# Attention value products cut into two column halves, and a reordered expert loop, in a fused attention and mixture-of-experts kernel

## The chip, the cores and the metric

The kernel runs on one core of a Trainium2 chip. TensorE (PE in the profile) multiplies matrices and writes to PSUM; VectorE (DVE), ScalarE (ACT) and GpSimd (POOL) do the rest, and SyncE (SP) issues most of the DMAs. The metric is the time of one execution on the device in microseconds (us), median of several runs. All arithmetic that matters here is in fp32.

## The reference

Two layers follow each other on an input of 4 sequences of 1024 tokens with 128 channels.

```python
x = x + layernorm(attention(layernorm(x)))        # 16 heads of 8 channels, rotary, causal
x = x + layernorm(ffn(layernorm(x)))
# attention: softmax(q @ k.T / sqrt(8) [+ causal]) @ v, then @ W_proj + b_proj
# ffn(x):
x = x + attention2(layernorm(x) * g + b)          # 16 heads of 8 channels, not causal
hn2 = layernorm(x) * g2 + b2
idx = argmax(hn2 @ gate_w + gate_b)               # one of 8 experts for each token
mid = relu(hn2 @ w1[idx] + b1[idx])               # 128 -> 512
y = mid @ w2[idx] + b2[idx]                       # 512 -> 128
return x + y
```

## The kernel before, in words

The work runs in three stages.

The first stage is the causal attention, the second the attention that is not causal. Each takes the four sequences one by one; while one sequence is attended, the next is prepared (norms, projections, rotary) and the one before is finished. A sequence is worked through in 4 groups of 4 heads, and a group in steps. A step is one block of 128 keys against one half (512) of the queries, for the group's 4 heads: 16 steps in a group that is not causal, 12 in a causal one, where the blocks on the diagonal are only 512, 384, 256 and 128 queries wide. A group's steps are 8 for each half of the queries (causal: 4 and 8), and at the end of a half ScalarE copies the sums out of the PSUM tile OB (line 670, `close`).

In a step TensorE makes four score matmuls (line 648, `stb<-QALL,KALL`, 64 of the array's 128 rows).
Beside this run the maxima of the next group, which the scores need as their shift. A unit of it is one head and 128 queries against all keys they may see: two matmuls of up to 512 keys (line 552, `slot<-KALL,QALL`, on the other 64 rows, so that a score and a unit's matmul can run at once), then one VectorE reduction over the whole slot (line 773, in causal groups line 769). There are two slots in PSUM, and the matmuls of a unit wait until VectorE has finished the unit two before it (`wait_slot_free`). A planner, `plan`, lays 32 units and the side work (norms, projections, transposes) over a group's steps, two units a step on average, three where causal steps are long.

The order on TensorE is fixed by the loop over a step's heads j: score j, then a half of an item of the plan (item 0 at j = 0 and 1, item 1 at j = 2 and 3), and at j = 2 the burst of the step before the last; further items come after the loop. `select` on GpSimd zeroes the upper triangle of a diagonal block (line 878, semaphore `masked`).

The third stage is the experts. Tokens are sorted by expert with scatters of GpSimd (line 1071) while weights are loaded (`w_loads`), then 40 slots of 128 tokens go through a software pipeline, `pipeline`, in which each engine has its stages with a lag in slots. TensorE transposes a slot (`turn`, pX), multiplies by w1 (`hidden`, pH, line 1250) and by w2 (`back`, pY, line 1260). VectorE copies the expert's weights (`fetch`, line 1148), adds biases and residuals and makes the last norm; GpSimd makes the inverse deviation (`inverse`, lines 1190 and 1193) and scatters the rows to the output (`send`, line 1202); SyncE loads the next use of one of the 10 buffers XS once its scatter has landed.

## Time and profile before

| | |
|---|---|
| median of 3 runs | 2105.77 us (2094.37 to 2119.68) |
| the profiled execution | 2109.31 us, its span 2107.6 us |
| mean granted TensorE clock | 0.805 of full speed |
| TensorE matmul, VectorE, ScalarE, GpSimd busy | 80%, 59%, 47%, 20% of the span |
| first stage, from 106 us to 908 us | 802 us |
| second stage, from 908 us to 1880 us | 972 us |
| sorting and loading, then 40 expert slots | 1921 to 1976 us, then 1983 to 2098 us |

Times in rows are us from the span's start. A row of the time line gives start, duration, engine, line, operation and tiles; in brackets stands how long the engine was idle before it and what released it. PE rows overlap, because matmuls are pipelined: the distance between two starts is what a matmul costs the queue. PEld is the weight load.

### The profile page before, as it was taken

Reading aid. Unit: us, or ns where it says so; the run is one execution under the profiler, and the core shown is the slowest. Engines: PE = TensorE matmul, PEld = TensorE weight load, DVE = VectorE, ACT = ScalarE, POOL = GpSimd, SP = SyncE. Lnnn points to the kernel's source line nnn. Section 1 sums busy time; section 2 is a strip of 40 time slices with the busy share of each in tenths; the row PEclk is TensorE's granted clock in tenths of the full one; section 3 lists DMA queues with packets and bytes.
Section 4 is the critical chain, followed back from the end, with each engine's and each line's share of the span. In section 5 each row is a group of like instructions: output and inputs, shape, how many; then the busy total and the mean of one; then the engine's idle time right before and its main releaser. Section 6 shows DMA issues by size and latency. Waiting matters only on the chain. (4 is left out here: it accounts for less than half of the span.)

```text
span 2107.6 us, 25489 instructions
## 1 busy us (share of the span) xinstructions
PE 1678.6 (80%) x8428; PEld 732.8 (35%) x8428; DVE 1236.7 (59%) x2490; ACT 995.2 (47%) x2142; POOL 421.5 (20%) x676
## 2 busy tenths in 40 slices
PE   2688888788888888878888888888888888862398
PEld 1333333333333333323223233222332333311398
DVE  6655555555555545676766666676667666603265
ACT  0145543454445444455666555665556665650143
POOL 3022113211321222112000121001110002003476
PEclk8577657675768576789999998997889998985699
DMA  3314232323222432242314232121322321116631
GB/s 108 69 33 115 65 83 65 94 66 84 76 84 55 104 91 61 51 94 77 136 49 140 67 101 60 45 66 46 101 61 51 69 60 35 29 49 177 223 89 54
DMA packets 64323, 167.69 MB, mean 80 GB/s; under 512 B 8085, under 2 KB 40088, under 8 KB 59816
## 3 DMA queue, kind: packets, MB, share of 16 engines
q1 hardware_dynamic: 60872, 157.70, 28.1%
q0 software_dynamic: 3328, 8.41, 1.1%
q8 instruction: 69, 1.13, 0.2%
q14 instruction: 54, 0.44, 0.1%
HBM read 113.64 MB, written 59.28 MB: 82 GB/s over the span
## 5 line engine op out<-in xcount | busy, mean ns | idle before, releaser
L726 ACT ACTIVATE PT<-stb 128x512 f32<-128x512 f32 (+3 forms) x1792 | 879.5, 553 | 814.2 <-PE stb L648 810.0
L552 PE MATMUL slot<-KALL,QALL 64*128 64x512 f32 (+3 forms) x1792 | 755.7, 499 | 209.0 <-DVE NM L773 87.2
L773 DVE TENSOR_REDUCE NM<-slot 128x1 f32<-128x1024 f32 x512 | 604.7, 1219 | 302.6 <-PE slot L552 302.2
L648 PE MATMUL stb<-QALL,KALL 64*128 64x512 f32 (+3 forms) x1792 | 736.7, 494 | 54.7 <-ACT PT L726 39.7
L769 DVE CUSTOM_DVE_ANT_0 JUNK<-slot,TRI 128x128 bf16<-128x128 f32 (+7 forms) x512 | 372.8, 755 | 315.5 <-PE slot L552 314.7
L648 PEld LDWEIGHTS stb<-QALL,KALL 64*128 64x128 f32 x1792 | 343.3, 221 | 615.4 <-ACT PT L726 389.1
L624 PE MATMUL OB<-PT,VG 128*9 128x512 f32 (+3 forms) x3584 | 517.2, 656 | 1.6 <-POOL PT L878 1.6
L552 PEld LDWEIGHTS slot<-KALL,QALL 64*128 64x128 f32 x1792 | 351.1, 223 | 397.1 <-issue 279.2
L878 POOL TENSOR_SCALAR_AFFINE_SELECT PT<-PT 128x512 f32<-128x512 f32 x128 | 81.5, 636 | 607.0 <-ACT PT L726 603.6
L870 POOL TENSOR_SCALAR NMP<-NM 128x16 bf16<-128x16 f32 x64 | 13.0, 203 | 696.3 <-DVE NM L773 646.7
L624 PEld LDWEIGHTS OB<-PT,VG 128*9 128x9 f32 x3584 | 54.8, 90 | 132.9 <-ACT PT L726 85.0
L1250 PE MATMUL pH<-XTS,WS 128*128 128x128 f32 x320 | 81.2, 399 | 0.0
L1250 PEld LDWEIGHTS pH<-XTS,WS 128*128 128x128 f32 x320 | 77.7, 327 | 0.2 <-ACT XTS L1216 0.2
L1225 ACT ACTIVATE MID<-pH,WS 128x128 f32<-128x128 f32 x160 | 45.6, 368 | 62.1 <-PE pH L1250 62.1
L579 PE MATMUL slot<-XT,CONST 128*128 128x512 f32 x96 | 58.5, 745 | 8.2 <-DVE NM L769 7.1
L1148 DVE COPY WS<-W 128x1156 f32 x40 | 29.8, 746 | 48.6 <-issue 48.6
L670 ACT COPY OT<-OB 128x512 f32<-128x512 f32 x64 | 37.5, 586 | 41.8 <-PE OB L624 41.0
L1239 PE MATMUL pX<-CONST,XS 128*128 128x128 f32 x40 | 11.5, 286 | 56.4 <-DMA XS<-sorted_scratch 56.4
L1202 POOL DMA_INDIRECT out_dram<-YS,XS x40 | 48.0, 1199 | 7.5 <-issue 7.5
L598 PE MATMUL slot<-CONST,NUM 128*128 128x128 f32 x128 | 23.0, 353 | 30.6 <-DVE NUM L786 17.5
L1216 ACT COPY XTS<-pX 128x128 f32<-128x128 f32 x40 | 11.2, 280 | 69.5 <-PE pX L1239 69.5
L1260 PE MATMUL pY<-WS,MID 128*128 128x128 f32 x320 | 42.4, 276 | 0.3 <-ACT MID L1225 0.3
(111 smaller groups left out, 832.2 us busy)
## 6 DMA issues: line engine op xcount, KB each, us to landing
KALL<-k_scratch SPq DMA_DIRECT2D x128, 256.0 KB
QALL<-q_scratch SPq DMA_DIRECT2D x128, 256.0 KB
heads_scratch<-OT SPq DMA_DIRECT2D x32, 512.0 KB, 11.8
q_scratch<-parts SPq DMA_DIRECT2D x32, 256.0 KB, 4.1
k_scratch<-kparts SPq DMA_DIRECT2D x8, 1024.0 KB, 12.3
sorted_scratch<-in_no_token SPq DMA_DIRECT2D x8, 962.5 KB
XS<-sorted_scratch SPq DMA_DIRECT2D x40, 192.5 KB, 2.4
NUM<-heads_scratch SPq DMA_DIRECT2D x8, 512.0 KB, 5.0
```

What stands on the lines that cost most here:

```text
L552: last = nc.tensor.matmul(slot(it)[:, c:e], w, KALL[HIGH:HIGH + ROWS, g % 2, j, c:e], start=True, stop=True)
L579: last = nc.tensor.matmul(o[:, c:c + HALF], wgt[f"{name}{prep}"], XT[:, c:c + HALF], start=True, stop=True)
L624: last = nc.tensor.matmul(OB[32 * j:32 * j + D + 1, off:HALF], VG[g][:, kt, j, :], PT[:, n % DEPTH, j, off:HALF], start=(kt == 0), stop=(k ...
L648: nc.tensor.matmul(stb[:, m % 3, off:HALF], KALL[LOW:LOW + ROWS, g % 2, j, kt * P:(kt + 1) * P], QALL[LOW:LOW + ROWS, g % 2, half, j, off: ...
L726: nc.scalar.activation(PT[:, n % DEPTH, j, off:HALF], stb[:, m % 3, off:HALF], ACT.Exp, scale=SCALE).then_inc(exp_done, 1)
L769: emptied(nc.vector.tensor_tensor_reduce(out=JUNK[:, slot_of(it) % 2, 0:keys], in0=slot(it)[:, 0:keys], in1=TRI[:, T - keys:T], scale=-1.0 ...
L773: emptied(nc.vector.tensor_reduce(NM[:, half, at:at + 1], slot(it)[:, 0:keys], AX.X, ALU.max, negate=True), it)
L878: nc.gpsimd.affine_select(own, own, [[0, HG], [1, P]], ALU.is_ge, 0.0, base=0, channel_multiplier=-1).then_inc(masked, 1)
L1202: nc.gpsimd.indirect_dma_start(out=out_rows, out_offset=bass.IndirectOffsetOnAxis(ap=XS[:, u, 3 * C:].bitcast(U32), axis=0), in_=YS[:, u, ...
L1225: last = nc.scalar.activation(MID[:, u % 2, f * P:(f + 1) * P], pH[:, u % 2, f * P:(f + 1) * P], ACT.Relu, bias=WS[:, u % DEEP, at:at + 1])
L1250: last = nc.tensor.matmul(pH[:, u % 2, f * P:(f + 1) * P], w_f, XTS[:, u % 2, :], start=True, stop=True)
L1260: last = nc.tensor.matmul(pY[:, u % 2, 0:C], MID[:, u % 2, f * P:(f + 1) * P], WS[:, u % DEEP, F + f * C:F + (f + 1) * C], start=(f == 0), ...
```

## The change

In the attention stages `weigh` gets a second argument. Part 0 works on the columns up to 256, part 1 on those from 256; a part that has no columns (part 0 of the diagonal blocks 256 and 128 wide) issues no matmul. At j = 1 TensorE now issues part 1 of the step before the last, at j = 3 part 0 of the step before. The waits (exponents, mask, OB copied out, values ready) stand in part 0, the start flag is set only by part 0 of the first block, and part 1 signals. ScalarE closes a half at j = 1 instead of j = 2.

In the experts w1 is used in contiguous blocks of 128 columns instead of every fourth column, w2's rows are loaded in the matching order, b1 is loaded as one [32, 128] tile and transposed by TensorE. The inverse is made for two slots at once, `norm` and `finish` come at lag 5 instead of 4, and the scatters go out in pairs at lag 5.

```diff
@@ -239,7 +239,7 @@
         mv = sb("mv", [P, max(NT, PER), 2])
         rstd = sb("rstd", [P, max(NT, PER)])
         halfneg = sb("halfneg", [P, NT])
-        epsilon = sb("epsilon", [P, 1])
+        epsilon = sb("epsilon", [P, 2])
         LG = sb("LG", [P, NT, E])
         top = sb("top", [P, NT, 8])
         pos8 = sb("pos8", [P, NT, 8], U32)
@@ -253,8 +253,8 @@
         s_init = sem("s_init")
         vg_set = sem("vg_set")
         s_tokens = [sem(f"s_tokens{b}") for b in range(B)]
-        s_before, s_sorted, w_in, counted, placed = (
-            sem(n) for n in ("s_before", "s_sorted", "w_in", "counted", "placed"))
+        s_before, s_sorted, w_in, counted, placed, b1_in, b1_turned, b1_set = (
+            sem(n) for n in ("s_before", "s_sorted", "w_in", "counted", "placed", "b1_in", "b1_turned", "b1_set"))
         s_cleared = sem("s_cleared")
 
 
@@ -607,24 +607,30 @@
                         elif not part:
                             {"turn": do_turn, "side": do_side}[it[0]](it)
 
-                    def weigh(n):
+                    def weigh(n, part):
 
                         g, half, kt, off, diag, last_kt, chunk = steps[n]
-                        pe.wait_ge(exp_done, HG * (n + 1))
-                        if diag:
-
-                            pe.wait_ge(masked, sum(x[4] for x in steps[:n + 1]))
-                        if kt == 0 and chunk >= 1:
-
-                            pe.wait_ge(o_evacuated, chunk)
-                        if chunk == 2 * (G - 1) and kt == 0:
-
-                            pe.wait_ge(vg_done, 1)
+                        left, right = (off, HALF // 2) if part == 0 else (max(off, HALF // 2), HALF)
+                        if part == 0:
+
+                            pe.wait_ge(exp_done, HG * (n + 1))
+                            if diag:
+
+                                pe.wait_ge(masked, sum(x[4] for x in steps[:n + 1]))
+                            if kt == 0 and chunk >= 1:
+
+                                pe.wait_ge(o_evacuated, chunk)
+                            if chunk == 2 * (G - 1) and kt == 0:
+
+                                pe.wait_ge(vg_done, 1)
+                        if left >= right:
+                            return
                         for j in range(HG):
-                            last = nc.tensor.matmul(OB[32 * j:32 * j + D + 1, off:HALF], VG[g][:, kt, j, :],
-                                                    PT[:, n % DEPTH, j, off:HALF], start=(kt == 0),
+                            last = nc.tensor.matmul(OB[32 * j:32 * j + D + 1, left:right], VG[g][:, kt, j, :],
+                                                    PT[:, n % DEPTH, j, left:right], start=(kt == 0 and part == 0),
                                                     stop=(kt == last_kt), skip_group_check=True)
-                        last.then_inc(av_done, 1)
+                        if part:
+                            last.then_inc(av_done, 1)
 
                     steps = [step for step, _ in ticks if step is not None]
                     n = 0
@@ -650,14 +656,17 @@
                                              start=True, stop=True).then_inc(st_full, 1)
                             if j // 2 < len(mine):
                                 item(mine[j // 2], j % 2)
-                            if j == 2 and n >= 2:
-                                weigh(n - 2)
+                            if j == 1 and n >= 2:
+                                weigh(n - 2, 1)
+                            if j == 3 and n >= 1:
+                                weigh(n - 1, 0)
                         for it in mine[2:]:
                             item(it)
                         n += 1
                     if n:
-                        weigh(n - 2)
-                        weigh(n - 1)
+                        weigh(n - 2, 1)
+                        weigh(n - 1, 0)
+                        weigh(n - 1, 1)
 
                 @block.scalar
                 def _(act):
@@ -725,9 +734,9 @@
                                 act.wait_ge(av_done, n - DEPTH + 1)
                             nc.scalar.activation(PT[:, n % DEPTH, j, off:HALF], stb[:, m % 3, off:HALF], ACT.Exp,
                                                  scale=SCALE).then_inc(exp_done, 1)
+                            if j == 1 and n >= 2:
+                                close(n - 2)
                             if j == 2:
-                                if n >= 2:
-                                    close(n - 2)
                                 empty_slots(items)
                         n += 1
                     if n:
@@ -990,16 +999,19 @@
         pR = moe.enter_context(nc.psum_tensor("pR", [P, 2, HALF], F32))
 
         w_loads = [(W[:, :, 0:F], w1.rearrange("e c f -> c e f"))]
-        w_loads += [(W[:, e, F:2 * F].rearrange("p (f c) -> p f c", f=NF), w2[e].rearrange("(p f) c -> p f c", f=NF))
+        w_loads += [(W[:, e, F:2 * F].rearrange("p (f c) -> p f c", f=NF), w2[e].rearrange("(f p) c -> p f c", f=NF))
                     for e in range(E)]
         w_loads += [(W[:, :, 2 * F:2 * F + C], b2.unsqueeze(0).to_broadcast([P, E, C]))]
-        w_loads += [(W[:, e, 2 * F + C:WIDE], b1[e].rearrange("(p f) -> p f", f=NF)) for e in range(E)]
+        B1T = sb("B1T", [E * NF, P], F32, moe)
+        turned_once = ExitStack()
+        pB = turned_once.enter_context(nc.psum_tensor("pB", [P, HALF], F32))
 
         with nc.Block() as block:
             @block.sync
             def _(sp):
                 sp.dma_start(BF[:], before).then_inc(s_before, 16)
                 sp.dma_start(IDS[:], token_ids).then_inc(s_before, 16)
+                sp.dma_start(B1T[:], b1.rearrange("e (f p) -> (e f) p", p=P)).then_inc(b1_in, 16)
                 for b in range(B):
                     for n, src in enumerate((hn_d, xa_d, x1_d)):
                         sp.dma_start(TOK[:, b * NT:(b + 1) * NT, n * C:(n + 1) * C], src[b])\
@@ -1014,6 +1026,14 @@
                 for n in range(2):
                     nc.tensor.matmul(pR[:, n, 0:B * NT * E], BF[:, n, :], OH[:].rearrange("p b te -> p (b te)"),
                                      start=True, stop=True).then_inc(counted, 1)
+                pe.wait_ge(b1_in, 16)
+                nc.tensor.transpose(pB[:, 0:E * NF], B1T[:], idf[0:E * NF, 0:E * NF]).then_inc(b1_turned, 1)
+
+            @block.scalar
+            def _(act):
+                act.wait_ge(b1_turned, 1)
+                nc.scalar.copy(W[:, :, 2 * F + C:WIDE], pB[:, 0:E * NF].rearrange("p (e f) -> p e f", f=NF))\
+                    .then_inc(b1_set, 1)
 
             @block.vector
             def _(dve):
@@ -1074,6 +1094,7 @@
                 pool.wait_ge(s_sorted, 16 * B * NT)
         end_iteration()
 
+        turned_once.close()
         slot_mem = ExitStack()
         XS = sb("XS", [P, PER, ROW], F32, slot_mem)
         XTS = sb("XTS", [P, 2, P], F32, slot_mem)
@@ -1179,32 +1200,36 @@
                     nc.vector.tensor_tensor(YS[:, u, :], YS[:, u, :], XS[:, u, 2 * C:3 * C], ALU.add)\
                         .then_inc(finished, 1)
 
-                pipeline(dve, [(add, 3), (bias, 1), (stats, 3), (fetch, 0), (grouped_in, 3), (norm, 4),
-                               (aggregate, 3), (finish, 4)], look_up)
+                pipeline(dve, [(add, 3), (bias, 1), (stats, 3), (fetch, 0), (grouped_in, 3), (norm, 5),
+                               (aggregate, 3), (finish, 5)], look_up)
 
             @block.gpsimd
             def _(pool):
                 def inverse(i, u, first):
 
+                    if u % 2 == 0:
+                        return
+                    pair = slice(u - 1, u + 1)
                     pool.wait_ge(measured, i * PER + u + 1)
-                    nc.gpsimd.tensor_tensor(rstd[:, u:u + 1], mv[:, u, 1:2], epsilon[:], ALU.add)\
-                        .then_inc(eps_added, 1)
+                    nc.gpsimd.tensor_tensor(rstd[:, pair], mv[:, pair, 1], epsilon[:], ALU.add).then_inc(eps_added, 2)
                     pool.wait_ge(eps_added, i * PER + u + 1)
-                    nc.gpsimd.tensor_tensor(rstd[:, u:u + 1], rstd[:, u:u + 1], halfneg[:, 0:1], ALU.pow)\
-                        .then_inc(inverted, 1)
+                    nc.gpsimd.tensor_tensor(rstd[:, pair], rstd[:, pair], halfneg[:, 0:2], ALU.pow)\
+                        .then_inc(inverted, 2)
 
                 def finished_in(i, u, first):
 
-                    pool.wait_ge(finished, i * PER + u + 1)
+                    if u % 2:
+                        pool.wait_ge(finished, i * PER + u + 1)
 
                 def send(i, u, first):
 
-                    nc.gpsimd.indirect_dma_start(
-                        out=out_rows, out_offset=bass.IndirectOffsetOnAxis(ap=XS[:, u, 3 * C:].bitcast(U32), axis=0),
-                        in_=YS[:, u, :], in_offset=None, bounds_check=B * T - 1, oob_is_err=False)\
-                        .then_inc(rows_out[u], 16)
-
-                pipeline(pool, [(finished_in, 4), (inverse, 3), (send, 4)])
+                    for v in (u - 1, u) if u % 2 else ():
+                        nc.gpsimd.indirect_dma_start(
+                            out=out_rows, out_offset=bass.IndirectOffsetOnAxis(ap=XS[:, v, 3 * C:].bitcast(U32), axis=0),
+                            in_=YS[:, v, :], in_offset=None, bounds_check=B * T - 1, oob_is_err=False)\
+                            .then_inc(rows_out[v], 16)
+
+                pipeline(pool, [(finished_in, 5), (inverse, 3), (send, 5)])
 
             @block.scalar
             def _(act):
@@ -1246,7 +1271,7 @@
                         pe.wait_ge(h_done, i * PER + u - 1)
                     for f in range(NF):
 
-                        w_f = WS[:, u % DEEP, 0:F].rearrange("c (p f) -> c f p", f=NF)[:, f, :]
+                        w_f = WS[:, u % DEEP, f * P:(f + 1) * P]
                         last = nc.tensor.matmul(pH[:, u % 2, f * P:(f + 1) * P], w_f, XTS[:, u % 2, :],
                                                 start=True, stop=True)
                     last.then_inc(h_full, 1)
```

## Rows read from the trace of the kernel before

**Rows 1.** Busy time by stretch; columns: stretch, length, engines, clock, DMA share, GB/s.

```profile
106.00:908.00 802.00, 675.53 (x3276) 282.69 (x3272) 441.09 (x1158) 359.20 (x822) 180.37 (x310) 0.70 0.29 74
908.00:1880.00 972.00, 825.80 (x4295) 299.14 (x4295) 628.62 (x815) 572.55 (x1100) 102.52 (x180) 0.91 0.26 70
404.00:421.00 17.00, 14.85 (x75) 6.31 (x74) 7.81 (x26) 7.53 (x20) 2.74 (x7) 0.50 0.49 139
...
1040.80:1068.50 27.70, 23.16 (x132) 7.94 (x132) 20.03 (x17) 17.37 (x34) 0.84 (x4) 1.00 0.38 96
...
1514.40:1548.80 34.40, 28.40 (x150) 11.46 (x150) 22.16 (x65) 18.77 (x36) 7.49 (x8) 0.87 0.04 17
...
1921.00:1976.00 55.00, 2.07 (x4) 1.17 (x4) 6.49 (x28) 0.00 (x0) 30.96 (x32) 0.50 1.02 318
1983.00:2098.00 115.00, 114.66 (x676) 114.29 (x677) 75.76 (x269) 52.02 (x200) 73.78 (x113) 0.98 0.29 83
```

**Rows 2.** Who waited for whom, whole span: us in total, times, longest.

```profile
DVE NM L773 <- PE slot L552: 302.2, 244, 5.9
```

**Rows 3.** Time line of one step of the second stage, to the next step's same place.

```profile
1612.35 0.47 PE L552 MATMUL slot<-KALL,QALL 64*128 64x512 f32 x1 [0.26 <-DVE NM L773]
...
1612.75 1.04 PE L624 MATMUL OB<-PT,VG 128*9 128x512 f32 x8
...
1613.73 0.50 PE L552 MATMUL slot<-KALL,QALL 64*128 64x512 f32 x1
...
1614.06 0.40 PE L648 MATMUL stb<-QALL,KALL 64*128 64x512 f32 x1
...
1614.29 2.36 DVE L773 TENSOR_REDUCE NM<-slot 128x1 f32<-128x1024 f32 x2 [0.96 <-PE slot L552]
...
1615.67 0.47 PE L552 MATMUL slot<-KALL,QALL 64*128 64x512 f32 x1 [0.26 <-DVE NM L773]
```

**Rows 4.** TensorE: a burst of 256 columns at full clock.

```profile
399.07 0.62 PE L624 MATMUL OB<-PT,VG 128*9 128x256 f32 x8
399.62 0.50 PE L648 MATMUL stb<-QALL,KALL 64*128 64x512 f32 x1
```

**Rows 5.** TensorE: a burst of 256 columns at half clock.

```profile
415.75 1.04 PE L624 MATMUL OB<-PT,VG 128*9 128x256 f32 x8
416.72 0.79 PE L648 MATMUL stb<-QALL,KALL 64*128 64x512 f32 x1
```

**Rows 6.** TensorE: bursts of two neighbouring long causal steps.

```profile
432.49 1.05 PE L624 MATMUL OB<-PT,VG 128*9 128x512 f32 x8
...
436.83 1.50 PE L624 MATMUL OB<-PT,VG 128*9 128x512 f32 x8
```

**Rows 7.** Time line of one expert slot.

```profile
2031.20 2.03 PE L1250 MATMUL pH<-XTS,WS 128*128 128x128 f32 x8
2031.30 0.29 DVE L1143 TENSOR_TENSOR YS<-pY,XS 128x128 f32<-128x128 f32 x1 [0.91 <-PE pY L1260]
...
2031.50 1.31 POOL L1202 DMA_INDIRECT out_dram<-YS,XS  x1 [0.20 <-issue]
...
2033.07 1.06 PE L1260 MATMUL pY<-WS,MID 128*128 128x128 f32 x8
...
2033.62 0.57 POOL L1193 TENSOR_TENSOR rstd<-rstd,halfneg 128x1 f32<-128x1 f32 x1
...
2034.07 0.39 PE L1250 MATMUL pH<-XTS,WS 128*128 128x128 f32 x1
```

**Rows 8.** Weight loads in the experts: count, busy us, mean ns.

```profile
L1250 PEld LDWEIGHTS pH<-XTS,WS 128*128 128x128 f32 x320 | 77.7, 327 | 0.2 <-ACT XTS L1216 0.2
...
L1260 PEld LDWEIGHTS pY<-WS,MID 128*128 128x128 f32 x320 | 39.6, 194 | 0.5 <-ACT MID L1225 0.5
```

**Rows 9.** Expert DMAs, 2000 to 2100 us: count, KB, us to landing.

```profile
XS<-sorted_scratch SPq DMA_DIRECT2D x29, 192.5 KB, 2.4
out_dram<-YS,XS POOLq DMA_INDIRECT x36, 2.6
```

## The prediction

> **What bounds the kernel now.** I read the busy time by stretch first [rows 1]. The reader is to see two things there. In the attention stages no engine is full: TensorE is busy 85% of the second stage, VectorE 65%, ScalarE 59%, and since a busy TensorE is not one at its peak, the question is which wait closes the loop. In the experts (1983 to 2098 us) TensorE is busy 114.66 of 115 us: there it is the bound.
>
> The list of waits names the attention's loop: VectorE waited for the maxima's slots 302.2 us in 244 waits, 1.24 us each [rows 2]. The time line of a step shows why [rows 3]. At 1612.35 the first half of a unit's matmul is issued, just when VectorE has freed its slot. Then comes the burst of the step two back, because it stands at j = 2, between the two halves of item 1. The second half is issued only at 1613.73 and completes the unit. VectorE, idle for 0.96 us, starts on it at 1614.29 (the row holds two reductions, 2.36 us, the second on the unit in the other slot). Only when the first of them is through is the slot free, and at 1615.67 the same place of the next step begins. So burst and reduction stand in one chain: 1615.67 - 1612.35 = 3.32 us a step, made of 0.40 (first half to burst), 0.98 (burst to second half), 0.56 (second half to VectorE), and 1.38 from there to the next first half (one reduction, 1.18, and its signal). TensorE itself would need less: three distances of 0.33 between pairs of a score and a unit's matmul (1614.06 - 1613.73), 0.40 and 0.98, together 2.37 us.
>
> **The burst moved and cut, second stage.** The new order of a step is pair, pair, half burst, pair, pair, half burst. No unit's matmuls have a burst between them any more, so that chain is gone. What is late next, with the same distances: TensorE needs 2 x 0.33 + 2 x 0.40 + 2 x 0.55, the last from a burst of 256 columns at full clock (399.62 - 399.07) [rows 4], that is 2.56 us. VectorE needs two reductions, 2.36. A slot's own chain, two pairs and signal and reduction, is 0.33 + 0.56 + 1.38 = 2.27, with no burst in it. ScalarE is busy 17.37 us of 8 steps [rows 1], 2.17 a step. TensorE is the longest, so a step goes from 3.32 to 2.56 and gains 0.76 us.
>
> What the cut costs is in that sum: two bursts of 0.55 instead of one of 0.98, 0.12 us, and one more 0.40 in place of 0.33, together 0.19 us at full clock. At half clock a burst of 256 takes 0.97 (416.72 - 415.75) [rows 5], again some 0.12 over its share of columns. Here a rule speaks against the change. The Trainium skill, TensorEngine Tiling (Array Packing), Key Properties, says that a change of tiling mode drains TensorE, and every burst is two such changes (64-row tiles to 32-column tiles and back). By that rule the number of drains doubles; the rows agree and price it at the 0.19 us above.
>
> The stage is 32 halves of 8 steps. Fifteen of them look like 1040.8 to 1068.5, 27.70 us, that is 3.46 a step. I take 5 us from each (8 x 0.76 = 6.1 less one, since a turn, a norm or a third item breaks the rhythm): 75 us. Fifteen carry side work, like 1514.4 to 1548.8 with 34.40 us and TensorE busy 28.40 [rows 1]: they wait for norms, DMAs and transposes too, and I take 2.7 each, 40 us, half of what the others give. The last two have no maxima, so only the price is left: 16 x 0.19 = 3 us lost. Sum 112 us. Bounds: 75 if side-work halves give nothing, 150 if all thirty give 5.
>
> **First stage.** Its 16 groups have 12 steps. In the first, short half the units see at most 512 keys and are one matmul, which no burst splits; in six of the eight steps of the second half a unit is split by the burst, 96 steps in all. A long step with three units takes 436.83 - 432.49 = 4.34 us [rows 6]. Its chain is as above with two reductions of some 1.05 in it; without the burst in it three reductions, 3.2 us, or TensorE with 2.56 + 2 x 0.33 = 3.2 are next, so some 1.1 us at full clock. At half clock TensorE is itself the bound (each column costs twice), and the step loses 0.1. The stage's clock is 0.70, 0.50 all through 404 to 421 [rows 1]: less than half of its time is at full clock. I take 0.5 us for each of the 96 split steps, 48 us, less 0.1 for the other 96, 10 us: 38. Bounds: -10 (a loss) and 100.
>
> **Waits that part 0 brings closer.** They stand one step nearer to what they wait for. The mask of GpSimd has a step's time, over 2 us; 0 to 5 us in all. OB of the last half must be copied out between part 1 at j = 1 and part 0 at j = 3: the copy takes about as long as an exponent (17.37 us for 32 of them and two others, 0.51 each [rows 1]), and TensorE gets there 0.55 + 0.33 + 0.40 = 1.28 us after the burst began, of which the burst with its drain is 0.62, so it may wait 0.1 us in 56 places: 5 us. Queued behind both are the next scores. ScalarE's copy at j = 1 delays an exponent whose score isn't there yet. Together I take 5 us lost, 0 to 20.
>
> **Experts.** A slot takes 2034.07 - 2031.20 = 2.87 us of TensorE: pH 1.87, pY and pX 1.00 [rows 7]. pH and pY both have eight matmuls of 128 columns, but w1 is read with a stride, and its weight load takes 327 ns against 194 [rows 8]. Contiguous, pH should cost what pY does, 0.89: TensorE then needs 1.89 us. Late next: VectorE, idle 0.91 of 2.87, so 1.96; GpSimd for two slots 0.85 for the inverse and 2 x 1.31 for the scatters [rows 7], 1.8 a slot; and the buffer XS. A slot of an even number is finished at lag 5 but sent a step later, behind its partner's inverse: from VectorE's end of that step 0.1 + 0.85, landing 2.6, load 2.4 [rows 9] and two signals, with the step itself 8.3 us, in which 4 slots are done: 2.1 to 2.2 each. I take 2.2: 40 x 0.67 = 27 us, less 2 for the longer tail: 25. Bounds: 12 (2.5 a slot) and 32.
>
> Between 1921 and 1976 us the DMA engines are full (share 1.02) [rows 1]. w2 comes in 512-byte rows instead of 2 KB, b1 in one transfer instead of eight of 16-byte pieces. Nothing in the rows prices either alone: 3 us either way, I take 0. The transpose and copy of b1 hide under the scatters, epsilon is set at the start.
>
> **Sum.** 112 + 38 - 5 + 25 = 170 us. From the profiled execution's 2109.31, which is 0.2% over the median, that gives 1939.
>
> **Rivals.** (1) The chain breaks in the plain halves only, side work and the clock hold the rest: 75 + 0 - 5 + 12 = 82, 2027 us. For it speaks that 17 of 32 halves and the whole first stage are irregular. (2) The clock follows: the split bursts keep TensorE evenly busy, the stage at 0.70 comes nearer to 0.91, and with it the causal steps shrink as in the upper bounds: 150 + 100 + 25 = 275, 1834 us. The Trainium skill, TensorE: Matmul & The Clock Gate, says that a TensorE kept continuously busy runs at the full clock. The trace disagrees in part: from 404 to 421 us it is busy 14.85 of 17 us at 0.50 [rows 1], so busy time alone doesn't bring it back. (3) The other side: the extra drain is the bound everywhere. That needs the slot's wait to come back at another place, for instance part 0's wait for the copy or the mask, with the scores of the next step behind it on TensorE's queue. Then 192 - 64 causal steps and 256 others pay 0.19, 73 us, and experts give 25 back: slower by 48, 2157 us. It decides if a step's period doesn't fall by more than 0.19 us; the rows speak against it, since 0.76 is free.
>
> **Chances.** Forecast (1880 to 1995) 0.66; rival 1 (up to 2060) 0.16; rival 2 (under 1880) 0.12; rival 3 0.06. The range takes the forecast and most of 1 and 2: 1865 to 2030. A measurement of this kernel tells about 1% from no change: faster by more 0.92, within 1% 0.03, slower by more 0.05.
>
> **What would show it.** A plain half of the second stage at about 22 us instead of 27.7, VectorE back to back but for some 0.2 us a step, its wait for slots under half of 302 us; bursts of 256 twice a step, 0.40 and 0.55 apart from their neighbours; the first stage's long steps at 3.3 us at full clock and unchanged at half; expert slots at 2.1 to 2.2 us with pH at 0.9. Wrong would be: TensorE waiting before part 0 for the mask or the copy; part 0 late because exponents are late; a lower granted clock in the first stage; TensorE in the experts waiting for XS.

## The result and the profile after

The changed kernel takes 1858.62 us (median of 4 runs, 1856.38 to 1870.49) where the kernel before, run beside it, takes 2112.72 (4 runs). The ratio is 0.8819, 95% interval 0.8745 to 0.8894. The forecast was 1939 with a range from 1865 to 2030: the direction and the chain in the second stage came as forecast, the size was too small, and the time lies 6 us under the low end. The profiled execution took 1857.72 us (span 1856.0) against 2109.31.

Here is the busy time by stretch, the same view as [rows 1]. The first two rows are the two attention stages, cut at ScalarE's copies of OB, 64 of them, one for each half: first copy to 32nd, 32nd to 64th. The rows after them are a long causal half, two regular halves of the second stage, a half with side work, and the experts.

```profile
109.90:815.20 705.30, 629.98 (x4250) 271.20 (x4247) 442.40 (x1153) 361.72 (x816) 177.89 (x304) 0.77 0.33 84
815.20:1640.80 825.60, 773.16 (x6343) 291.25 (x6343) 632.60 (x815) 593.63 (x1099) 103.08 (x181) 0.93 0.31 83
...
388.00:410.00 22.00, 20.62 (x180) 8.11 (x180) 16.59 (x40) 15.43 (x35) 4.00 (x9) 0.98 0.28 71
...
937.30:958.00 20.70, 20.55 (x196) 7.30 (x198) 19.77 (x17) 17.88 (x35) 0.84 (x4) 1.00 0.49 153
958.00:978.50 20.50, 20.21 (x194) 6.96 (x192) 18.69 (x16) 18.08 (x35) 1.53 (x6) 1.00 0.13 31
...
1337.30:1369.50 32.20, 29.51 (x213) 12.69 (x212) 22.40 (x66) 19.48 (x37) 7.49 (x8) 0.84 0.08 29
...
1734.00:1846.00 112.00, 88.14 (x680) 83.39 (x680) 77.18 (x276) 53.91 (x200) 64.91 (x74) 0.90 0.33 98
```

The kernel before, cut at the same two places (the rows in [rows 1] are cut at round numbers near them):

```profile
112.50:907.80 795.30, 669.03 (x3241) 279.77 (x3241) 437.82 (x1149) 355.06 (x814) 177.70 (x304) 0.70 0.29 74
907.80:1879.90 972.10, 825.80 (x4295) 299.14 (x4295) 628.62 (x815) 572.66 (x1099) 102.64 (x181) 0.91 0.26 70
...
625.70:654.60 28.90, 24.75 (x131) 9.71 (x131) 16.02 (x39) 15.20 (x35) 3.98 (x9) 0.78 0.15 33
```

So the first stage gave 795.3 - 705.3 = 90 us, the second 972.1 - 825.6 = 146.5, the experts and the end 12.5 (227.7 before, 215.1 after), and the work ahead of the first stage's first copy 2.6: together 251.6 us, all of the difference of the two profiled spans (2107.6 and 1856.0). Two more things are to be seen. TensorE is now busy 94% of the second stage and 99% of the regular half at 937.3, where VectorE has 19.77 of 20.70: the two are level. And the granted clock rose in both stages, 0.70 to 0.77 and 0.91 to 0.93, by an edit that doesn't touch it.

The waits, us in total, times, longest. The first row is the causal stage's reductions before, the second the same after, the third answers to [rows 2]:

```profile
DVE JUNK L769 <- PE slot L552: 314.7, 284, 6.9
...
DVE JUNK L778 <- PE slot L552: 220.9, 279, 7.3
DVE NM L782 <- PE slot L552: 138.8, 107, 4.8
...
PE pX L1264 <- DMA XS<-sorted_scratch: 66.3, 10, 56.9
```

The time line of TensorE in a step of the second stage, which answers to [rows 3] (L629 is now the burst, L654 the scores; the maxima's matmuls, L552, start beside the scores):

```profile
1397.35 0.62 PE L629 MATMUL OB<-PT,VG 128*9 128x256 f32 x8
1397.90 0.50 PE L654 MATMUL stb<-QALL,KALL 64*128 64x512 f32 x1
...
1398.24 0.39 PE L654 MATMUL stb<-QALL,KALL 64*128 64x512 f32 x1
...
1398.56 0.62 PE L629 MATMUL OB<-PT,VG 128*9 128x256 f32 x8
1399.11 0.50 PE L654 MATMUL stb<-QALL,KALL 64*128 64x512 f32 x1
...
1399.78 0.62 PE L629 MATMUL OB<-PT,VG 128*9 128x256 f32 x8
```

A step is two half bursts with two pairs behind each: 1399.78 - 1397.35 = 2.43 us, where it was 3.32. No distance of more than 0.55 is left in it: TensorE waits for nobody. The reductions wait 138.8 us instead of 302.2 in the second stage, and 220.9 instead of 314.7 in the first.

### The profile page after: what moved, and what is told of

It is laid out like the page before. It is cut to its first block and busy times, and to the rows that moved or that the text cites. A ratio compares the mean times of both kernels' runs of the same rounds, so it can differ in the third digit from the quotient of the medians.

```text
span 1856.0 us, 31599 instructions
## 1 busy us (share of the span) xinstructions
PE 1557.8 (84%) x11501; PEld 684.5 (37%) x11501; DVE 1243.3 (67%) x2490; ACT 1024.3 (55%) x2143; POOL 413.7 (22%) x636
## 5 line engine op out<-in xcount | busy, mean ns | idle before, releaser
L735 ACT ACTIVATE PT<-stb 128x512 f32<-128x512 f32 (+3 forms) x1792 | 913.5, 550 | 568.5 <-PE stb L654 525.5
L552 PE MATMUL slot<-KALL,QALL 64*128 64x512 f32 (+3 forms) x1792 | 696.7, 473 | 105.5 <-DVE NM L778 41.3
L654 PE MATMUL stb<-QALL,KALL 64*128 64x512 f32 (+3 forms) x1792 | 741.8, 483 | 20.0 <-PEq L297 15.9
L782 DVE TENSOR_REDUCE NM<-slot 128x1 f32<-128x1024 f32 x512 | 608.0, 1220 | 140.1 <-PE slot L552 138.8
L629 PE MATMUL OB<-PT,VG 128*9 128x256 f32 (+1 forms) x6656 | 559.7, 413 | 8.6 <-ACT OT L679 4.0
L778 DVE CUSTOM_DVE_ANT_0 JUNK<-slot,TRI 128x128 bf16<-128x128 f32 (+7 forms) x512 | 375.7, 756 | 230.0 <-PE slot L552 220.9
L654 PEld LDWEIGHTS stb<-QALL,KALL 64*128 64x128 f32 x1792 | 321.7, 209 | 378.2 <-ACT PT L735 294.8
L552 PEld LDWEIGHTS slot<-KALL,QALL 64*128 64x128 f32 x1792 | 319.2, 214 | 259.9 <-issue 160.5
L629 PEld LDWEIGHTS OB<-PT,VG 128*9 128x9 f32 x6656 | 101.9, 89 | 303.9 <-issue 224.7
L1264 PE MATMUL pX<-CONST,XS 128*128 128x128 f32 x40 | 12.5, 312 | 66.3 <-DMA XS<-sorted_scratch 66.3
L1275 PE MATMUL pH<-XTS,WS 128*128 128x128 f32 x320 | 47.1, 294 | 2.5 <-ACT XTS L1241 1.8
L694 ACT CAST NMT<-slot 48x128 f32<-48x128 bf16 x64 | 16.2, 253 | 56.2 <-PE slot L563 56.2
L938 POOL TENSOR_SCALAR rstd<-mv 128x8 f32<-128x8 f32 x20 | 5.0, 249 | 183.3 <-DVE mv L815 182.9
```

The source lines that it names most:

```text
L552: last = nc.tensor.matmul(slot(it)[:, c:e], w, KALL[HIGH:HIGH + ROWS, g % 2, j, c:e], start=True, stop=True)
L629: last = nc.tensor.matmul(OB[32 * j:32 * j + D + 1, left:right], VG[g][:, kt, j, :], PT[:, n % DEPTH, j, left:right], start=(kt == 0 and p ...
L654: nc.tensor.matmul(stb[:, m % 3, off:HALF], KALL[LOW:LOW + ROWS, g % 2, j, kt * P:(kt + 1) * P], QALL[LOW:LOW + ROWS, g % 2, half, j, off: ...
L735: nc.scalar.activation(PT[:, n % DEPTH, j, off:HALF], stb[:, m % 3, off:HALF], ACT.Exp, scale=SCALE).then_inc(exp_done, 1)
L778: emptied(nc.vector.tensor_tensor_reduce(out=JUNK[:, slot_of(it) % 2, 0:keys], in0=slot(it)[:, 0:keys], in1=TRI[:, T - keys:T], scale=-1.0 ...
L782: emptied(nc.vector.tensor_reduce(NM[:, half, at:at + 1], slot(it)[:, 0:keys], AX.X, ALU.max, negate=True), it)
```

## The experiments

Each was run beside the kernel before (medians 2106.5 to 2110.1 there), and the ratio is to that one. "Stage 1" and "stage 2" are the two stretches cut at ScalarE's copies, with the granted clock in them; "rest" is from the 64th copy to the end. The three stretches come from one profiled execution of each kernel. The attention of e4 and e8 is that of before, and their second stages took 976.4 and 996.3 us against 972.1, at clocks of 0.905 and 0.880 against 0.914. So a difference of some 20 us between two stretches says little unless the clocks agree.

| kernel | median us | ratio, 95% interval | stage 1, clock | stage 2, clock | rest |
|---|---|---|---|---|---|
| before | 2112.72 | | 795.3, 0.70 | 972.1, 0.91 | 227.7 |
| after | 1858.62 | 0.8819 [0.8745, 0.8894] | 705.3, 0.77 | 825.6, 0.93 | 215.1 |
| e1_attention_only | 1878.23 | 0.8916 [0.8825, 0.9008] | 716.4, 0.75 | 820.5, 0.93 | 227.7 |
| e2_whole_j1 | 1961.80 | 0.9298 [0.9189, 0.9407] | 766.8, 0.71 | 854.7, 0.93 | 227.9 |
| e3_cut_j2 | 2105.45 | 1.0019 [0.9965, 1.0073] | 778.2, 0.74 | 975.9, 0.91 | 230.1 |
| e4_experts_only | 2097.16 | 0.9963 [0.9918, 1.0009] | 790.8, 0.70 | 976.4, 0.91 | 214.9 |
| e5_spread_two_back | 1860.35 | 0.8836 [0.8780, 0.8891] | 699.6, 0.77 | 814.3, 0.95 | 228.6 |
| e6_cut_both_j1 | 1951.21 | 0.9235 [0.9177, 0.9293] | 749.6, 0.75 | 866.4, 0.91 | 228.6 |
| e7_scores_twice | 2132.16 | 1.0114 [1.0054, 1.0173] | 805.8, 0.71 | 978.1, 0.90 | 228.0 |
| e8_w1_only | 2104.25 | 0.9973 [0.9941, 1.0005] | 778.0, 0.73 | 996.3, 0.88 | 223.5 |
| e9_spread_and_experts | 1846.52 | 0.8791 [0.8713, 0.8870] | 691.1, 0.79 | 823.9, 0.93 | 213.5 |
| e10_twenty_buffers | 1842.95 | 0.8766 [0.8689, 0.8843] | 694.9, 0.78 | 819.7, 0.94 | 209.3 |
| e11_whole_j3 | 1880.39 | 0.8954 [0.8878, 0.9031] | 696.2, 0.77 | 837.3, 0.94 | 228.4 |
| e12_whole_last | 1916.51 | 0.9104 [0.9045, 0.9163] | 719.9, 0.76 | 859.2, 0.93 | 229.3 |

### What the two halves of the change are worth: e1 and e4

e1 has the new attention loop with the experts of before, e4 the attention of before with the new experts.

> Before, with the changed attention loop alone and the experts as they were. If the two parts don't meet, this gives the attention's share of the gain, some 235 of 250 us: 1870 to 1885 us. If the experts' new order had a larger share than the stretches show, it stays over 1900.

> Before, with the changed experts alone (contiguous w1, b1 through TensorE, inverse for two slots, lag 5). By the stretches of the two profiles 10 to 15 us faster than before, 2095 to 2103; by my prediction's 2.2 us a slot it would be 25.

e1 is at 0.8916 and e4 at 0.9963, an interval that includes 1. Both came as expected. The attention makes all of the large gain. In the stretch behind the 64th copy, which the attention's clock doesn't reach, the experts gain 227.7 - 214.9 = 12.8 us in e4 and 12.5 in the changed kernel: half of the 25 that I had put down.

### The place or the cut: e2, e3 and e6

e2 keeps the burst whole and two steps back, and moves it to j = 1. e3 cuts it and leaves both parts at j = 2. e6 has both parts at j = 1. ScalarE's copy of OB stays at j = 2 in e2 and e3 and stands at j = 1 in e6.

```diff
-                            if j == 2 and n >= 2:
+                            if j == 1 and n >= 2:      # e2
                                 weigh(n - 2)
...
                             if j == 2 and n >= 2:      # e3; j == 1 in e6
-                                weigh(n - 2)
+                                weigh(n - 2, 0)
+                                weigh(n - 2, 1)
```

> Before, with the uncut burst of 512 columns moved from j = 2 to j = 1, behind item 0 instead of between the halves of item 1; nothing else. Theory A (the chain through the half-filled slot was the loss, cutting is only a price): TensorE needs 3 x 0.33 + 0.40 + 0.98 = 2.37 us a step in the second stage, not more than with the cut, so nearly the whole attention gain comes, 1850 to 1890 us. Theory B (the small bursts, evenly spread, are what feeds ScalarE and VectorE): under half of it comes, over 1990 us. Theory C (the clock): the first stage's granted clock stays near 0.70 and its 795 us fall by less than 40.

> Before, with the burst cut in two halves of 256 columns that stand one behind the other at j = 2, where the whole burst stood. Theory A: the chain is kept and the burst in it is 0.12 us longer, 384 times: 2110 to 2160 us, 45 us over before where all of it is on the path. Theory B: cutting itself helps, under 2090 us.

> The attention change alone, but both halves of the burst of the step two back stand one behind the other at j = 1. Theory A2: the second chain is back, with 0.12 us more in it: the whole burst at j = 1 (1962 us) plus 0 to 45, so 1955 to 2005 us. If cutting as such gave the 83 us (shorter instructions, a steadier clock): 1870 to 1900.

The cut alone does nothing: e3 is at 1.0019, its second stage 975.9 us against 972.1 at the same clock. Neither theory's window for e3 was met: the 45 us that the cut was to cost there don't appear. The trace says why. The two parts back to back take 0.98 us at full clock, as one burst does, and not twice 0.55:

```profile
1040.53 1.05 PE L629 MATMUL OB<-PT,VG 128*9 128x256 f32 x16
1041.51 0.50 PE L654 MATMUL stb<-QALL,KALL 64*128 64x512 f32 x1
```

The move alone does much: e2, with a whole burst, takes 854.7 us for the second stage, 117 of the 146.5 us, though its 1962 us miss the 1850 to 1890 of theory A by 72. That is the chain of [rows 3]: as long as the burst stood between a unit's two matmuls, VectorE waited for it and the slot's return waited for VectorE. In the trace of before 300 of 440 bursts stand so (97 of them in the first stage), in e3's also 300, in that of after and of every kernel with a moved burst none. e6 agrees with e2 in its time (1951 and 1962, intervals that overlap), so the cut gives nothing that counts at j = 1 either (17 us less in the first stage, at a clock of 0.75 for 0.71, and 12 more in the second).

What e2 lacks is in this time line of a regular step of it (L624 is the burst, L648 the scores, L726 the exponent):

```profile
1483.55 1.04 PE L624 MATMUL OB<-PT,VG 128*9 128x512 f32 x8
...
1484.52 0.50 PE L648 MATMUL stb<-QALL,KALL 64*128 64x512 f32 x1
...
1485.06 1.58 ACT L726 ACTIVATE PT<-stb 128x512 f32<-128x512 f32 x3 [0.53 <-PE stb L648]
...
1485.71 0.18 PEld L648 LDWEIGHTS stb<-QALL,KALL 64*128 64x128 f32 x1 [0.32 <-ACT PT L726]
...
1486.14 0.62 PE L624 MATMUL OB<-PT,VG 128*9 128x512 f32 x4
```

A new chain shows: for 0.97 us TensorE makes no score, ScalarE runs dry (idle 0.53 us), its first exponent of the new step starts at 1485.06, and the score that reuses that one's buffer can go only at 1485.71, since stb has three. The step is 1486.14 - 1483.55 = 2.59 us: the burst, a score to its exponent, the exponent, and the score and its distance to the burst. That is 0.16 over the 2.43 of the changed kernel. In e2 two scores stand 1.40 us apart around the burst (1483.12 to 1484.52); with half bursts it is 0.87 at most (1398.24 to 1399.11). ScalarE then runs dry less often: in the three halves from 937.3 to 999.2 us of the changed kernel it waits for scores 2.9 us in 7 times, in the three from 1473.3 to 1536.7 of e2 14.4 us in 26.

### Where in the step: e5, e11 and e12

e5 has the two cut parts apart, at j = 1 and j = 3, but both two steps back. e11 has a whole burst at j = 3. e12 puts the whole burst behind the step's third items. In all three ScalarE's copy of OB stands at j = 3.

```diff
                             if j == 1 and n >= 2:
-                                weigh(n - 2, 1)
-                            if j == 3 and n >= 1:
-                                weigh(n - 1, 0)
+                                weigh(n - 2, 0)        # e5
+                            if j == 3 and n >= 2:
+                                weigh(n - 2, 1)
...
+                            if j == 3 and n >= 2:      # e11
+                                weigh(n - 2)
                         for it in mine[2:]:
                             item(it)
+                        if n >= 2:                     # e12, in place of e11's
+                            weigh(n - 2)
```

> The attention change alone, but both halves of the burst belong to the step two back: part 0 at j = 1, part 1 at j = 3 (so no part trails by one step). The run with the whole burst at j = 1 left 83 us of the gain away; its time line shows a new chain there, burst (0.98) - score - exponent - score, since stb has three buffers. Theory A2 (spreading the burst over the step breaks this second chain): the same as the attention change alone, 1868 to 1890 us. Theory T (it is the closer trailing, one step instead of two, that gives the 83 us): 1930 us or more.

> Before, with the whole burst of 512 columns at j = 3 behind item 1 (and ScalarE's copy of OB at j = 3). Neither half of a unit is split, the burst stands in one piece. Theory A2 (two chains: the split slot, and burst - score - exponent - score with three stb): the same as the whole burst at j = 1, 1950 to 1975 us. If a whole burst is only bad at j = 1 (by what follows it in the step): under 1920 us.

> Before, with the whole burst at the very end of a step, behind the further items (third units, turns) instead of before them as at j = 3; in steps with two items it is the same place. At j = 3 the first stage took 696 us, at j = 1 767 us. Theory S (in three-unit steps the burst must come right behind the second unit, when both slots are full and VectorE has two reductions to do; behind the third unit TensorE first waits for a slot with the burst still to do): the second stage stays at 837 us, the first goes back to 740 us or more, total 1920 to 1965. Theory R (only j = 1 and the split place are bad, whatever comes next): first stage 690 to 710, total 1870 to 1895.

e5 takes 1860.35 us with the old experts, 18 less than e1 (their intervals touch) and under the 1868 to 1890 expected: part 0 gains nothing by trailing one step instead of two. e11, a whole burst at j = 3, is as fast as e1 (1880 and 1878). That refutes the expectation of 1950 to 1975, by which it should have been as slow as e2. The chain over the three stb is there in it, though: the same regular half of the second stage takes 22.7 us in e11 and 22.4 in e2 at full clock, and 20.7 to 20.9 in the five kernels with spread parts. What e2 lacks beyond that it loses elsewhere. e11's second stage is 837.3 us against 814.3 to 825.6 of those five, so the cut with its spread buys 12 to 23 us there; in its first stage it is no worse than they are (696.2 against 691.1 to 716.4). Cutting is a detail; the place is the change.

In the first stage e11 beats e2 by 70 us with the same burst, one at j = 3 and one at j = 1. I held that the burst must come right behind the unit that fills the second slot and ahead of the third items. e12 was to show that: it should have lost all of it in the first stage and nothing in the second. It lost 24 us in the first and 22 in the second, and its 1916.51 us lie in neither window, so that reason explains at most a third of the 70. Another part is the clock. Here is e2 in a long half and in a regular half of the second stage, both at full clock:

```profile
169.30:192.20 22.90, 18.74 (x129) 7.65 (x129) 15.91 (x39) 14.92 (x36) 4.28 (x11) 1.00 0.30 103
1004.50:1026.90 22.40, 21.20 (x132) 8.11 (x132) 20.09 (x18) 17.36 (x36) 0.85 (x4) 1.00 0.51 148
```

and the same half of the changed kernel:

```profile
165.10:186.90 21.80, 20.45 (x180) 8.24 (x181) 16.67 (x40) 15.42 (x36) 5.05 (x14) 1.00 0.33 109
```

22.90 and 21.80: at the same clock the two differ by 1.1 us. Where e2 is far behind, its clock is lower too: the long half that starts at 573.9 us before (35.5 us at 0.79 there) takes 38.0 us at 0.64 in e2 and 30.5 at 0.93 in the changed kernel. So e2's stage has a worse order and, with it, less clock (0.71 against 0.77). Which of the two leads was not isolated.

### The clock: e7

The second rival had said that the clock follows the evenness of TensorE's work. e7 is the kernel before with one score matmul of each first-stage step issued twice, identical, at j = 2: more work for TensorE at the same place, no other result.

```diff
+                            if a == 1 and j == 2:
+                                nc.tensor.matmul(stb[:, m % 3, off:HALF], KALL[LOW:LOW + ROWS, g % 2, j, kt * P:(kt + 1) * P],
+                                                 QALL[LOW:LOW + ROWS, g % 2, half, j, off:HALF],
+                                                 start=True, stop=True)
                             nc.tensor.matmul(stb[:, m % 3, off:HALF], KALL[LOW:LOW + ROWS, g % 2, j, kt * P:(kt + 1) * P],
...
```

> Before, with one score matmul of four (j = 2) issued twice in the first stage alone, into the same place; the result is the same. 192 more matmuls, of which TensorE had the room in its wait for the slot. Theory K (the first stage is slow because TensorE's clock is granted at half, and more work in the same steps lifts it): the stage's clock rises from 0.70 to 0.74 or more and the stage gets no longer than 10 us, or even shorter; total 2090 to 2120. Theory L (the stage goes by its chain and the clock follows nothing): the clock stays at 0.70 and each extra matmul costs 0.33 to 0.59 us where TensorE has no room, 30 to 80 us more: 2140 to 2190.

The stage took 805.8 us at 0.71 instead of 795.3 at 0.70: TensorE was busy 688.08 us of it instead of 669.03, and the clock didn't rise to speak of. More work alone, with the split units still there, doesn't lift it, and it costs 22 us of the whole (1.1%). That is between the windows of the two theories: the clock did what theory L said, the cost was less than its 30 us. e7 adds work without spreading it, so it doesn't test the evenness that the rival spoke of.

That the clock takes part is seen in other runs. e8 and e4 leave the attention as it was, and yet the first stage took 778.0 us at 0.735 in e8, 790.8 at 0.703 in e4 and 795.3 at 0.701 in the kernel before: some 17 us for 0.034, 5 us for each 0.01. The same long half that took 28.90 us at 0.78 before (625.70 to 654.60, above) was run in e8, with the same instructions, at 0.97:

```profile
617.00:641.80 24.80, 19.85 (x131) 8.03 (x129) 16.22 (x40) 15.08 (x35) 3.98 (x9) 0.97 0.18 46
```

and its like in e1, with the new order and nearly the same clock:

```profile
386.10:408.30 22.20, 21.05 (x180) 8.32 (x181) 16.45 (x40) 15.45 (x35) 4.00 (x9) 0.96 0.24 59
```

28.9 to 24.8 is clock alone, 24.8 to 22.2 is the order alone. Where the clock comes back in such a half, it is worth more than the order.

### The experts: e8, e9 and e10

e8 takes contiguous w1 but leaves the inverse single, the lags 4 and each scatter by itself. e9 is e5's attention with the changed experts. e10 is e9 with 20 buffers a round instead of 10, so that no XS is loaded twice within reach.

```diff
-                pipeline(pool, [(finished_in, 5), (inverse, 3), (send, 5)])
+                pipeline(pool, [(finished_in, 4), (inverse, 3), (send, 4)])     # e8
...
-PER = 10
+PER = 20                                                                       # e10
```

> Before, with contiguous w1 (and w2, b1 loaded to match), but the inverse for each slot alone, lags 4 and single scatters as before. With the pair the inverse took 1.21 us for two elements a row against 0.57 for one, and XS was waited for. Theory: GpSimd's chain of a slot (0.18 + 0.57 + 1.31 and signals, 2.35) is next: the 40 slots go from 2.87 to 2.35 us, 20 us faster than before, about 2087, and 5 to 10 faster than the changed experts. If the pairing paid: slower than the changed experts, over 2100.

> The spread burst of the step two back (1860 us without the experts' change) together with the changed experts. If the two parts add up as before (13 us in the experts' stretch): 1847 us, 1838 to 1856; if the closer trailing of the changed kernel was worth something, not below its 1858.6.

> The same with 20 buffers XS and YS for the 40 expert slots instead of 10, so a slot's buffer is loaded again long before its turn. Theory X (the changed experts wait for XS to be scattered and loaded again): the mean slot falls from 2.4 to 2.1 us, the stretch gets 10 us shorter, about 1837. Theory P (GpSimd's stretched inverse is the bound by itself): the mean slot stays at 2.35 or more, within 3 us of the run with 10 buffers.

The contiguous read did to pH what was said of it. The weight loads, count, busy us and mean ns, answer to [rows 8]:

```profile
L1275 PEld LDWEIGHTS pH<-XTS,WS 128*128 128x128 f32 x320 | 42.3, 206 | 4.6 <-ACT XTS L1241 2.6 <-issue 1.7
...
L1285 PEld LDWEIGHTS pY<-WS,MID 128*128 128x128 f32 x320 | 41.3, 202 | 0.5 <-ACT MID L1250 0.5
```

But from the second slot to the last, the mean distance from one pX to the next went from 2.85 us only to 2.49 (median 2.87 to 2.14), in e8 to 2.62. One thing that is late now is GpSimd's inverse, once for a pair of slots (the time line of VectorE and GpSimd in the changed kernel):

```profile
1768.87 0.74 DVE L1169 COPY WS<-W 128x1156 f32 x1
...
1768.94 1.25 POOL L1216 TENSOR_TENSOR rstd<-rstd,halfneg 128x2 f32<-128x2 f32 x1
...
1770.30 0.35 DVE L1180 TENSOR_SCALAR YS<-YS,mv,rstd 128x128 f32<-128x128 f32 x1 [0.69 <-POOL rstd L1216]
```

Two elements take 1.25 us, VectorE stands 0.69 us for them, and everything queued behind it (the aggregate, the next slot's add and bias) stands too. Over the whole stretch VectorE waits so 10.2 us in 14 times. In [rows 7] one element took 0.57. The second element adds 0.15, as a pair that meets no copy shows:

```profile
1777.94 0.72 POOL L1216 TENSOR_TENSOR rstd<-rstd,halfneg 128x2 f32<-128x2 f32 x1
```

That the companion makes up the rest is to be seen in e8, which has single inverses:

```profile
2039.72 0.57 POOL L1205 TENSOR_TENSOR rstd<-rstd,halfneg 128x1 f32<-128x1 f32 x1
...
2043.19 0.74 DVE L1160 COPY WS<-W 128x1156 f32 x1
...
2043.20 1.17 POOL L1205 TENSOR_TENSOR rstd<-rstd,halfneg 128x1 f32<-128x1 f32 x1
```

The same instruction takes 0.57 us by itself and 1.17 when VectorE's copy of the weights started 0.01 us ahead of it; the copy ends at 2043.93, and 0.44 us after that the pow is through.

The wait for XS, which the prediction had named as a wrong sign, is there: 66.3 us in the row above, of which 56.9 is the start of the stage, so 9.4 us. e10 takes it away: 58.8 in all with 58.3 the start. Its stretch is 4.2 us shorter than e9's (209.3 and 213.5) and the median slot 1.90 us instead of 2.05. So the reload is worth some 4 of those 9 us; theory X had said 10, theory P at most 3. How the rest of the missing time divides between the inverse and other things isn't shown: no run changes the inverse alone. In e10 one distance just behind the seam of its two rounds takes 6.4 us with no wait for XS in it, and behind the two longest distances of the changed kernel, 4.7 us each, the granted clock is 0.6 to 0.8. e8 gained 4 us in its stretch, where I had expected 20, and is 8.6 us slower there than the changed experts, where I had expected 5 to 10 faster: so the pairing paid. In e8 VectorE waits 24.5 us for the inverse. The strided load alone was never worth its 0.9 us a slot, with VectorE and GpSimd close behind it.

e9 at 1846.52 and e10 at 1842.95 are the fastest versions, 12 and 16 us under the changed kernel; their intervals overlap with its own. e9 came as expected (1847).

## Where the prediction failed, and what was right in it

The forecast was 170 us and the profiled executions differ by 252. Of the 82 us between them the first stage makes 52, the second 34, the work ahead of the first copy 3, and 5 are the waits that I had taken off by themselves and that are in the stages' figures; the experts gave 12 less than forecast.

**The chain** (3.32 us of burst and reduction) was right. It is what went: no unit is split, e3 shows that the cut without the move gives nothing, and e2 and e11 that the chain goes with a whole burst too. The step came to 2.43 us, not 2.56: I had put 0.40 between a pair and a burst, twice, from the one such distance in [rows 3], but that stood behind a matmul that had waited for its slot. Behind a pair that runs on, it is 0.32 (1398.56 - 1398.24). The 0.55 of [rows 4] held (1397.90 - 1397.35).

**Second stage, 112 us: mis-sized, 146.5.** The reading of one step was good, the count of the halves wasn't. I had 15 regular halves at 5 us and 15 with side work at 2.7. Counted over both traces, 23 of the first 30 halves have at most 21 instructions of VectorE, and they went from 689.8 to 542.7 us, 6.4 each: a little over the 8 x 0.76 = 6.1 of the working, from which I had taken one; the most regular ones went from 27.70 to 20.7. The seven with much side work, like 34.40 to 32.20, went from 243.6 to 246.0 together: nothing. Their clocks moved both ways (one went from 34.2 us at 0.90 to 45.5 at 0.62, another from 39.2 at 0.74 to 29.5 at 1.00), but no kernel has them under 238 us. The two without maxima gained 1.8 where I had them lose 3. So the time came from the regular halves alone, and there are half as many again as I took. Some 10 of the 146.5 us may be clock (an estimate: 0.914 to 0.928 at the 7 us for each 0.01 by which e8's second stage differs from that of before).

**First stage, 38 us: the step that failed, 90.** Two of its premises were wrong.

The first: I took the stage's clock of 0.70 as given. It rose to 0.77. By the 5 us for each 0.01 of e8 some 35 of the 90 us are clock and 55 the order's (an estimate). All of the rise is in the long halves, 0.75 to 0.87 in the mean; the short ones have 0.60 before and after.

The second: "At half clock TensorE is itself the bound", and the step loses 0.1. Here is one step of a long half, the same before and after, both at 0.50 throughout (stretch, length, engines, clock), and TensorE in that of before:

```profile
626.55:631.59 5.04, 4.54 (x19) 1.86 (x19) 1.97 (x4) 2.41 (x5) 0.00 (x0) 0.50 0.53 119
...
573.74:577.99 4.25, 4.25 (x27) 1.55 (x26) 1.84 (x5) 2.89 (x6) 0.00 (x0) 0.50 0.48 108
...
627.84 0.76 PE L552 MATMUL slot<-KALL,QALL 64*128 64x512 f32 x1 [0.50 <-DVE NM L769]
```

TensorE waited for VectorE's slot at half clock as well, and the step gained 0.8 us. The third to the sixth step of a group, which multiply the same columns by the values before and after if taken together, went from 14.60 to 13.76 us at 0.50 (sums of medians: 4.06, 3.03, 3.08, 4.43 and 3.07, 2.34, 3.08, 5.27). So the short halves, which I had lose with the others, went from 260.6 to 249.4 at an unchanged clock, and the long ones from 534.7 to 455.9. (The copies that bound a half come a quarter of a step earlier in the changed kernel, so a little of this may only have moved between short and long.)

At full clock the split steps gave about what was forecast, but not all of them. The eighth step of a group went from 4.10 us (631.59 to 635.69) to 3.09, against the 1.1 of the working:

```profile
391.72 0.62 PE L629 MATMUL OB<-PT,VG 128*9 128x256 f32 x8
...
393.61 0.62 PE L629 MATMUL OB<-PT,VG 128*9 128x256 f32 x8
```

(two half bursts of one step, 1.89 apart, the next 1.20 on at 394.81). The 4.34 of [rows 6] spans parts of the ninth and the tenth step and isn't its counterpart. A whole long half at full clock gained less than six times 1.1: 24.8 us in e8 to 22.0 and 22.2, as shown above.

**The waits of part 0, 5 us lost: about that size.** Ahead of its burst matmuls TensorE was idle 8.6 us in the whole span, 4.0 of it for OB's copy and 2.7 for the mask, where it was 1.6 before. None of it shows as a loss beside the gains of the stages.

**Drains.** The cost of the cut was right where the parts stand apart (0.55 twice for 0.98) and was paid in the sum. The second pair of changes of tiling mode, against which the Trainium skill, TensorEngine Tiling (Array Packing), Key Properties, speaks, buys more than it costs: e11 without it is 12 to 23 us slower in the second stage. With the parts back to back, e3, where there is no change of mode between them, they take the 0.98 us of one burst. That agrees with the page: the price of 0.12 us shows only where other matmuls stand between the parts.

**Experts, 25 us: mis-sized, 12.5.** pH was right; the slot was put at 2.2 us and took 2.49. One term that was wrong is "GpSimd for two slots 0.85 for the inverse", a price from one element beside no copy: the pair takes 0.72 for the power alone and up to 1.25 together with the copy, and VectorE waits 10.2 us for it in all. The wait for XS, 9.4 us, which the 2.2 was meant to cover, is another. How the missing 12.5 us divide between them stays open.

**The rivals.** The second, that the clock follows, had a true half: the order gains and the clock adds to that. Its 1834 us is nearer to 1858.6 than 1939 is. It was given 0.12 because of the stretch 404 to 421, busy at 0.50. Short halves like it are at 0.50 to 0.60 still (738.5 to 753.5 and 374.1 to 388 us), but that was a fact about short halves and not about the stage: the clock rose in the long ones. That the result lies near rival 2 is in part luck, since its experts' 25 us and its reason, that evenness lifts the clock, weren't borne out by a run. The third was refuted by every run with a moved burst. The experiments leave open what lifts the clock, and how the 70 us between e2 and e11 in the first stage divide between order and clock.

## What to carry to other kernels

Between the matmuls that together make one unit for another engine, put nothing long: look in the time line for what stands between a unit's first and last matmul, and move it before you cut it. When a chain breaks, read the next one in the same way, with its buffers counted, and count over the whole trace how many stretches are of which kind instead of halving by eye. When TensorE's clock is under full in a stage, a gain there can have a second part that comes from the clock: forecast it as a range, from the same code's runs at different clocks. And don't call TensorE the bound at half clock before the rows there show that it waits for nobody.

## What the runs showed of the chip

Time and clock of the same kernel lie on a line. The kernel before was run 19 times beside e1 to e4, from 2085.9 us at a mean granted clock of 0.825 to 2133.51 at 0.786. A straight line through these runs has 13 us for each 0.01 and leaves 2 us of scatter. The changed kernel took 1856.38 at 0.831 and 1870.49 at 0.819, 12 for each 0.01. That accounts for most of the scatter of a kernel's runs; what makes the clock differ between runs of the same code isn't shown.

A small instruction of GpSimd beside a copy of VectorE takes twice as long: 0.57 and 1.17 us for the same power (`pow`) of 128x1. The Trainium skill, SBUF — State Buffer, sections "SBUF: two separate sides" and "Who interferes with whom", says that VectorE and GpSimd share a pair of ports, that one of them holds it for a whole instruction, and that a copy of VectorE in float32 within SBUF is such a one. The trace agrees: the pow that starts 0.01 us behind a copy of 0.74 us ends 0.60 later than one alone.
